# Late adjacency products in the first pass of a two-layer graph kernel

## The diff under test

Pass 1 gets a third kind of product. In steps after a chunk is ready, up to two late products of (chunk, quad of four groups) run at the end of a step: the chunk's blocks of the four groups, stored before the chunk was ready, are loaded back from DRAM into one of two slots, TensorE multiplies them (192 columns) into `mid_bank`, and VectorE adds the result to the quad's sums, which are loaded from DRAM and stored there again. Steps in which `mid_bank` serves the node update take none. Pass 2 multiplies only chunks that neither `direct` nor a late product has done; it now begins every batch with the stored sums. The direct products' batches are paired by quad, the adjacency is one tensor, and `put` on VectorE loads both start registers ahead of its wait. The builds are unchanged. QUAD is 4, LATE (slots for blocks) 2, BACK (slots for sums) 4.

```diff
@@ -135,9 +138,44 @@
     SUMMED = [min(GROUPS, -int(-(CN * (c + 1) + SLACK) // per_group) + 1) for c in range(CHUNKS)]
     READY = [SUMMED[c] + 6 for c in range(CHUNKS)]
 
+    QUADS = GROUPS // QUAD
+    GAP = 4
+
     def ready_for(b):
 
-        return sum(READY[c] <= 2 * b + 2 for c in range(CHUNKS - 1))
+        first = b // 2 * 2 if b // 2 < QUADS else b
+        return sum(READY[c] <= 2 * first + 2 for c in range(CHUNKS - 1))
+
+
+
+    waiting = [(c, q) for c in range(CHUNKS - 1) for q in range(QUADS) if c >= ready_for(2 * q)]
+    LATE_AT, LATE_STEP, LATE_FRONT = {}, [], []
+    late_of = [[] for _ in range(QUADS)]
+    for s in range(GROUPS):
+        LATE_AT[s] = []
+        if any(SUMMED[c] <= s < SUMMED[c] + GAP for c in range(CHUNKS)):
+            continue
+        while waiting and len(LATE_AT[s]) < 2:
+            c, q = waiting[0]
+            if s < max(READY[c], QUAD * q + QUAD + 3):
+                break
+            waiting.pop(0)
+            n = len(LATE_STEP)
+            assert not late_of[q] or LATE_STEP[late_of[q][-1]] + 3 <= s
+            LATE_FRONT.append(late_of[q][-1] if late_of[q] else None)
+            late_of[q].append(n)
+            LATE_STEP.append(s)
+            LATE_AT[s].append((n, c, q))
+
+    LATE_QUAD = [q for s in range(GROUPS) for _, _, q in LATE_AT[s]]
+
+    def late_by(s):
+
+        return sum(at < s for at in LATE_STEP)
+
+    def multiplied(b):
+
+        return ready_for(b) + (len(late_of[b // 2]) if b // 2 < QUADS else 0)
 
     def direct_upto(b):
 
@@ -145,7 +183,7 @@
 
     def pieces(b):
 
-        low = ready_for(b)
+        low = multiplied(b)
         first = [(low, low + 1)] if low % 2 else []
         return first + [(c, c + 2) for c in range(low + low % 2, CHUNKS, 2)]
 
@@ -154,8 +192,11 @@
 
     table1 = nc.dram_tensor("table1", (N, D), F32, kind="Internal").ap()
     table2 = nc.dram_tensor("table2", (N, D), F32, kind="Internal").ap()
-    adjacency = [nc.dram_tensor(f"adjacency{h}", (HALF[h], P, ROW), F32, kind="Internal").ap() for h in range(2)]
-    partial = nc.dram_tensor("partial", (BATCHES, P, COLS), F32, kind="Internal").ap()
+    adjacency = nc.dram_tensor("adjacency", (GROUPS, P, ROW), F32, kind="Internal").ap()
+    partial = nc.dram_tensor("partial", (P, BATCHES * COLS), F32, kind="Internal").ap()
+    QCOLS = QUAD * GC
+    CW = BLK * GC
+    assert all(multiplied(b) > 0 for b in range(BATCHES))
 
     with ExitStack() as ctx:
         def sb(name, shape, dt=F32):
...
@@ -254,7 +295,15 @@
         place_hot = bld[:, 896:896 + 4 * W].rearrange("p (s c) -> p s c", s=2)
         iota_key = sb("iota_key", [P, KEYS], F16)
         iota_lo = sb("iota_lo", [P, P, 4], F16)
-        s_stage = sb("s_stage", [P, 2, COLS])
+
+        assert STAGE * ROW + 2 * COLS + 2 * QCOLS <= 10 * GE
+        s_stage = stage[:, STAGE * ROW:STAGE * ROW + 2 * COLS].rearrange("p (s c) -> p s c", s=2)
+
+        late_piece = sb("late_piece", [P, LATE, QUAD * CW])
+        late_own = sb("late_own", [P, 2, QCOLS])
+        late_sum = [late_own[:, 0, :], late_own[:, 1, :]] + [
+            stage[:, STAGE * ROW + 2 * COLS + i * QCOLS:STAGE * ROW + 2 * COLS + (i + 1) * QCOLS] for i in range(2)]
+        assert len(late_sum) == BACK
 
         ident = sb("ident", [P, P])
...
@@ -466,29 +525,51 @@
 
                 skip = ready_for(g // 2) * BLK * GC
                 sp.wait_ge(tile_kept, (g + 1) * T)
-                dram, at = kept_group(g)
-                sp.dma_start(dram[at, :, skip:ROW], stage[:, g % STAGE * ROW + skip:(g % STAGE + 1) * ROW]
+                sp.dma_start(adjacency[g, :, skip:ROW], stage[:, g % STAGE * ROW + skip:(g % STAGE + 1) * ROW]
                              ).then_inc(adj_stored[g % STAGE], 16)
 
             def store_partial(b):
                 n = direct_upto(b)
                 sp.wait_ge(direct_kept, n)
-                sp.dma_start(partial[b, :, :], s_stage[:, n % 2, :]).then_inc(s_stored[n % 2], 16)
+                sp.dma_start(sums_of(b, 1), s_stage[:, n % 2, :]).then_inc(s_stored[n % 2], 16)
+
+            def load_late(n, c, q, fresh):
+
+                if fresh:
+                    for slot in range(STAGE):
+                        sp.wait_ge(adj_stored[slot], 16 * (q + 1))
+                wait_count(sp, late_done, n - LATE + 1)
+                sp.dma_start(late_piece[:, n % LATE, :].rearrange("p (g w) -> p g w", g=QUAD),
+                             adjacency[QUAD * q:QUAD * q + QUAD, :, c * CW:(c + 1) * CW].rearrange("g p w -> p g w")
+                             ).then_inc(late_loaded[n % LATE], 16)
+                front = LATE_FRONT[n]
+                if front is not None:
+                    sp.wait_ge(late_stored[front % BACK], 16 * (front // BACK + 1))
+                elif ready_for(2 * q):
+                    for b in (2 * q, 2 * q + 1):
+                        i = direct_upto(b)
+                        sp.wait_ge(s_stored[i % 2], 16 * ((i + 1) // 2))
+                if front is not None or ready_for(2 * q):
+                    if n >= BACK:
+                        sp.wait_ge(late_stored[n % BACK], 16 * (n // BACK))
+                    sp.dma_start(late_sum[n % BACK], sums_of(2 * q, 2)).then_inc(late_back[n % BACK], 16)
+
+            def store_late(n, q):
+                sp.wait_ge(late_kept, n + 1)
+                sp.dma_start(sums_of(2 * q, 2), late_sum[n % BACK]).then_inc(late_stored[n % BACK], 16)
 
             def load_partial(b):
-                n = direct_upto(b) - 1
-                if n >= SLOTS:
+                if b >= SLOTS:
                     sp.wait_ge(piece_used, FIRST_PIECE[b - SLOTS + 1])
-                sp.dma_start(s_back[:, n % SLOTS, :], partial[b, :, :]).then_inc(s_loaded[n % SLOTS], 16)
+                sp.dma_start(s_back[:, b % SLOTS, :], sums_of(b, 1)).then_inc(s_loaded[b % SLOTS], 16)
 
             def load_piece(b, n, low, high):
                 slot = n % PIECES
                 if n >= PIECES:
                     sp.wait_ge(piece_used, n - PIECES + 1)
                 width = (high - low) * BLK * GC
-                dram, at = kept_group(2 * b)
                 sp.dma_start(piece[:, slot, 0:2 * width].rearrange("p (g w) -> p g w", g=2),
-                             dram[at:at + 2, :, low * BLK * GC:high * BLK * GC].rearrange("g p w -> p g w")).then_inc(piece_loaded[slot], 16)
+                             adjacency[2 * b:2 * b + 2, :, low * CW:high * CW].rearrange("g p w -> p g w")).then_inc(piece_loaded[slot], 16)
 
             def store_out(c, slot):
                 wait_step(sp, out_staged, c)
...
@@ -504,8 +585,12 @@
                         b = s // 2 - 2
                         if b < BATCHES and ready_for(b):
                             store_partial(b)
+                    for n, c, q in LATE_AT.get(s - 1, []):
+                        store_late(n, q)
                     if SLOTS <= s + 4 < GROUPS:
                         load_ea(s + 4, s % TWO)
+                    for n, c, q in LATE_AT.get(s + 1, []):
+                        load_late(n, c, q, q not in LATE_QUAD[:n])
 
             def fast_end():
...
@@ -514,10 +599,11 @@
                 for s in range(2):
                     n = direct_upto(BATCHES - 1)
                     sp.wait_ge(s_stored[s], 16 * sum(i % 2 == s for i in range(1, n + 1)))
+                for s in range(BACK):
+                    sp.wait_ge(late_stored[s], 16 * len(range(s, len(LATE_STEP), BACK)))
                 chunk = 0
                 for b in range(BATCHES):
-                    if ready_for(b):
-                        load_partial(b)
+                    load_partial(b)
                     for i, (low, high) in enumerate(pieces(b)):
                         load_piece(b, FIRST_PIECE[b] + i, low, high)
...
@@ -962,9 +1048,25 @@
                 if half == 1:
                     last.then_inc(direct_done, 1)
 
+            def late(s):
+
+                for i, (n, c, q) in enumerate(LATE_AT.get(s, [])):
+                    if i == 0:
+                        wait_count(pe, late_kept, n)
+                        wait_count(pe, x1_made, sum(SUMMED[k] < s for k in range(CHUNKS)))
+                    pe.wait_ge(h2_staged, c + 1)
+                    pe.wait_ge(late_loaded[n % LATE], 16 * (n // LATE + 1))
+                    held = late_piece[0:NP, n % LATE, :].rearrange("p (g h c) -> p g h c", g=QUAD, c=GC)
+                    for h in range(BLK):
+                        last = pe.matmul(half_of(mid_bank, h)[:, i * QCOLS:(i + 1) * QCOLS],
+                                         h2[:, (c * BLK + h) * D:(c * BLK + h + 1) * D], held[:, :, h, :],
+                                         start=(h < 2), stop=(h >= BLK - 2))
+                    last.then_inc(late_done, 1)
+
             def make_g(c, half):
                 cols = (0, SPLIT * NP) if half == 0 else (SPLIT * NP, CN)
                 if half == 0:
+                    wait_count(pe, late_kept, late_by(SUMMED[c]))
```

(48 more changed lines are left out.)

## The program it belongs to

```python
# x: 6250x64; 206,250 edges (src, dst sorted), edge_attr: 206250x64
h = relu(layernorm(x))
m = relu(concat(h[src], edge_attr) @ W1 + b1) @ W2 + b2
agg = segment_sum(m, dst, 6250)
x = x + relu(concat(h, agg) @ U1 + c1) @ U2 + c2
h = relu(layernorm(x))
x = x + segment_sum(h[src] * edge_weight[:, None], dst, 6250)
```

## Where the time went without the edit

| | |
|---|---|
| median of 3 runs | 2671.53 us (2670.55 to 2677.78) |
| profiled execution | 2670.9 us, span 2669.0 us |
| TensorE matmul busy | 2054.8 us (77%) |
| VectorE, ScalarE busy | 1312.7 us (49%), 974.2 us (37%) |
| GpSimd busy | 1698.9 us (64%), of it 1656.6 us indirect gathers |
| direct products (L960), pass 2 products (L1032) | 4230 and 5870 matmul records |
| chain that ended last | GpSimd 62%, "issue" 19%, DMA 9%, PE 9% |

### Its profile

One profiled execution on the slowest core, in us unless ns is written; L12 is line 12 of the kernel. 1 busy time (PEld: TensorE's weight loads), 2 busy tenths in 40 slices (PEclk: granted clock), 3 DMA queues, 4 the chain that ended last, 5 costly groups with the idle time before them and its releaser, 6 DMA issues.

```text
span 2669.0 us, 57208 instructions
## 1 busy us (share of the span) xinstructions
PE 2054.8 (77%) x21651; PEld 1750.0 (66%) x21651; DVE 1312.7 (49%) x4334; ACT 974.2 (37%) x2419; POOL 1698.9 (64%) x1659
## 2 busy tenths in 40 slices
PE   5756666767776776777777778877888888999998
PEld 5555555656655665656666666666677767878886
DVE  6655555555555555546555555555555651111122
ACT  3334344444444444434444434444444431000111
POOL 6777777777777777777777777777777771000000
PEclk9988878888888888888988888889889889999997
DMA  3454545454444444444334333333333226999995
GB/s 88 129 181 160 165 154 170 153 169 140 140 142 146 129 132 133 119 118 126 108 108 113 96 96 94 96 84 85 74 79 77 65 60 239 401 377 385 365 355 154
DMA packets 422423, 414.27 MB, mean 155 GB/s; under 512 B 288562, under 2 KB 374178, under 8 KB 416000
## 3 DMA queue, kind: packets, MB, share of 16 engines
q1 hardware_dynamic: 369348, 354.89, 38.4%
q0 software_dynamic: 52064, 53.17, 10.6%
q10 hardware_dynamic: 732, 2.48, 0.4%
HBM read 258.64 MB, written 151.74 MB: 154 GB/s over the span
## 4 chain that ended last, share of the span: by engine, by line
POOL 62%; issue 19%; DMA 9%; PE 9%; DVE 1%; SPq 0%; DVEq 0%; ACT 0%; POOLq 0%
POOL rows L608 62%; DMA stage<-adjacency 8%; PE pair L1032 4%; PE pair L1039 1%; PE pair L1022 1%; PE pair L864 1%; PE pair L1045 1%; DMA x_all<-in_x_dram 1%; SPq L490 0%; PE pair L852 0%; DVEq L1363 0%; PE pair L960 0%; PE pair L1053 0%; DVE nodes L1368 0%; DVE mean L1140 0%
## 5 line engine op out<-in xcount | busy, mean ns | idle before, releaser
L608 POOL DMA_INDIRECT rows<-table,idx x1616 | 1656.6, 1025 | 512.1 <-issue 492.2
L721 ACT COPY stage<-pair 128x300 f32<-128x300 f32 x1616 | 622.5, 413 | 692.0 <-PE pair L946 689.8
L946 PE MATMUL pair<-bld 128*128 128x300 bf16 x4848 | 815.9, 316 | 4.5 <-DVE bld L1329 4.5
L923 PE MATMUL pair<-w1b,rings 128*128 128x128 f32 x1616 | 311.8, 353 | 535.4 <-DVE rings L1305 535.1
L923 PEld LDWEIGHTS pair<-w1b,rings 128*128 128x128 f32 x1616 | 264.7, 248 | 592.6 <-DVE rings L1305 592.0
L946 PEld LDWEIGHTS pair<-bld 128*128 128x128 bf16 x4848 | 552.7, 120 | 135.8 <-DVE bld L1329 7.9
L1329 DVE TENSOR_TENSOR bld<-bld,part 128x512 bf16<-128x512 bf16 x1212 | 433.8, 413 | 0.0
L1323 DVE TENSOR_TENSOR bld<-iota_lo,lo 128x512 bf16<-128x512 f16 x404 | 172.7, 428 | 468.4 <-PE pair L946 465.8
L1325 DVE TENSOR_SCALAR bld<-iota_key,key 128x300 bf16<-128x300 f16 x1616 | 383.1, 300 | 0.0
L1305 DVE TENSOR_TENSOR rings<-rows,pair 128x512 f32<-128x512 f32 x202 | 138.6, 686 | 468.3 <-DMA rows<-table,idx 468.0
L1032 PE MATMUL pair<-stage,h 125*64 125x96 f32 x5870 | 298.8, 253 | 26.1 <-DMA stage<-adjacency 23.3
(11 more groups left out here) (131 smaller groups left out, 782.5 us busy)
## 6 DMA issues: line engine op xcount, KB each, us to landing
stage<-adjacency SPq DMA_DIRECT2D x270, 480.0 KB, 9.4
rings<-in_edge_attr_dram SPq DMA_DIRECT2D x202, 256.0 KB
adjacency<-stage SPq DMA_DIRECT2D x28, 1200.0 KB
rows<-table,idx POOLq DMA_INDIRECT x1616
adjacency<-stage SPq DMA_DIRECT2D x20, 1080.0 KB
adjacency<-stage SPq DMA_DIRECT2D x20, 960.0 KB
adjacency<-stage SPq DMA_DIRECT2D x20, 840.0 KB
adjacency<-stage SPq DMA_DIRECT2D x20, 720.0 KB
```

What stands on the lines that cost most here:

```text
L608: pool.indirect_dma_start(out=rows[:, slot, t, :], out_offset=None, in_=table, in_offset=bass.IndirectOffsetOnAxis(ap=idx[:, g, t:t + 1], ...
L721: act.copy(tiles[:, g % STAGE, :, t * WT:(t + 1) * WT], build_bank[i % 3][:, 0:KEYS].rearrange("p (h w) -> p h w", w=WT)).then_inc(tile_ke ...
L923: last = pe.matmul(bank[:, a * P:(a + 1) * P], eaT[:, slot, a, :], w1b2[:, :], start=True, stop=True)
L946: last = pe.matmul(build_bank[i % 3][:, 0:KEYS], hot_w[q % 2][k][:, :, u], hot_key[q % 2][:, u, :], start=(k == 0), stop=(k == PARTS - 1))
```

## On the chip

Change in run time: -3.0%.

The kernel after takes 2593.22 us, median of eight runs (2588.84 to 2603.26), against 2673.39 us (2670.55 to 2678.30) for the kernel before, timed beside it. The ratio is 0.9702, 95% interval 0.9685 to 0.9718: 80 us less, where about 176 us less was predicted. The time lies 8 us above the stated range.

A forecast was written before the change was run, and what follows sets the result against it. GpSimd's gathers were taken to bound pass 1, and VectorE's chain of two sums pass 2 after the change. 2671.5 us less 203 for pass 2 plus 25 for lengthening gave about 2,495 us, range 2,440 to 2,585.

The forecast's parts named there:

- GpSimd's gathers set it: Pass 1: GpSimd issues gathers without a break, 152 in the 200 us stretch, a group of eight taking 10.5 us.
- the late products fit into TensorE's wait for gathered rows: Pass 1: a step with two late products costs TensorE 1.9 us, about its idle time of 1.8 us a group.
- blocks loaded back: Pass 1, opposing case: late piece loads stall TensorE 2.5 us in about 105 steps, giving 2,730 us; chance of slower 0.07.
- 94 were reckoned: Pass 1: direct records at 47 ns each, doubled for twice the columns, make a ten-record late product about 0.95 us.
- The 25 us allowed for lengthening: Pass 1: 25 us added to the forecast time for steps that overrun and waits for loads.
- 207 products moved: Pass 2 to pass 1: 207 products, 414 of 587 chunk-batches, move; 173 stay, about 1.7 a batch.
- The queues' share in pass 2: End of the kernel: moved loads leave it, where they took the queues' whole time, share 1.04.
- about 2.1 us a batch: Pass 2: at around two chunks a batch, 101 batches take 212 us in place of roughly 415, 203 us less.
- the chain through VectorE's two sums: Pass 2: the floor is placing product, two dependent VectorE sums and back, about 2.1 us a batch.
- 77 VectorE instructions, three a batch: Last stretch of pass 2 before the change: these in roughly 54 us before the tail gave about 2.1 us a batch.

## Afterwards

### Why the prediction was wrong

The main cause of the measured outcome: the change removed 7 in 10 of the chunk products of pass 2, and what is left there runs at half of TensorE's clock. The granted clock was 0.50 in all of pass 2 (2240 to 2580 us, TensorE 339.1 of 340 us busy) where it had been 0.99 (2240 to 2630 us before). With extra products, of no use to the output, in the first 22 batches of pass 2 alone, the clock came back and the kernel took 2516.92 us in place of 2593.22: 76 us less with more work. With the old order of VectorE's placing on top it took 2507.61 us.

- Pass 1, right in its length. The prediction said that GpSimd's gathers set it and that the late products fit into TensorE's wait for gathered rows. GpSimd's last gather started at 2204.1 us, against 2211.1 before, and TensorE stalled 0.2 us in all for blocks loaded back. A late record took 107 ns where 94 were reckoned. The wait gave only 13.2 of the 29.9 us that the late products took in a 200 us stretch (34.4 us before, 21.2 after); most of the rest came with a higher granted clock (0.95 against 0.89), at which TensorE's other groups took less time and which the prediction had not reckoned with. With the late work left out altogether the kernel took 2601.38 us, not less than 2593.22. The 25 us allowed for lengthening did not arise; they made the miss smaller.
- The work left in pass 2, right: 207 products moved (2,070 records), and 1,730 of 5,870 chunk records stayed. The queues' share in pass 2 fell from 1.02 to 0.51.
- The step that failed: "about 2.1 us a batch", 212 us for 101 batches of pass 2. The prediction took the chain through VectorE's two sums for what sets a batch once TensorE has less to do, read its length off the end of the kernel before, and left TensorE's clock out. Measured, at the half clock, a one-chunk batch took 2.91 us and a two-chunk batch 3.56 us, all of it TensorE's own time. 29 and 72 of them make 84 + 256 = 340 us. The 128 us of difference, less the 25 us that pass 1 did not need, is 103 us; the miss was 98 us. The remaining 5 us were not traced.
- The 128 us have two parts, by an estimate from these runs. With the clock held up by extra products ahead of them, a two-chunk batch took 2.46 us and waited 0.40 us in it for VectorE's sums. So at the full clock the chain does set a batch, as predicted, but at 2.46 us and not 2.1, which is 36 us over 101 batches. The other 92 us are the clock.
- Where the 2.1 us came from: 77 VectorE instructions, three a batch, were set against 54 us. But all 77 belong to a stretch of 69 us; 66 of them lie in its first 54 us, and that gives 2.45 us a batch. Even this is a mix of two clock levels. The granted clock of the whole stretch was 0.79: full down to its last batches and 0.50 in them, where only one chunk was left (the identity product took 0.46 us at 2636.92 us and 0.74 us at 2640.05 us). A two-chunk batch took 2.26 us in it and a one-chunk batch at the half clock 2.91 us. The row was there to warn of the clock.
- Why it stays down: at the turn of the passes TensorE waits 1.5 us for stored sums and 1.8 us for the last features, and the clock falls in both kernels. Before, it was back within 6 us of the first chunk products (2233 to 2238 us), which came as 160 records in a row. After, single chunks between small products keep TensorE occupied at the half clock and do not bring it back. Two-chunk batches can keep a full clock if they enter with one, as the run with work added ahead of them alone shows (1.00 granted from 2300 to 2480 us), but did not restore it.
- What was ruled out: busier late steps of pass 1 as the reason for the low clock (without late products it was 0.50 as well, and with extra work in every batch of pass 2 it was 1.00 behind the same pass 1); the new order of VectorE's placing (put back alone: 2590.65 us); and the pause between the passes as the only way to lose the clock (in the kernel before it fell in the one-chunk batches at the end, behind no wait of TensorE longer than 0.55 us). At the full clock the new order does cost: a two-chunk batch took 2.46 us with it and 2.28 us without, since TensorE waited 0.40 us instead of 0.20 for the sums.

The Trainium skill, page "TensorE: Matmul & The Clock Gate", Part 1, says that the half clock is the default and that activity releases it. The rise before, behind 160 records in a row, and the fall in the pause of both kernels agree with it. By the same rule a TensorE that is busy throughout pass 2 should have been given the full clock, and here the measurement differs and decides: with 339.1 of 340 us busy in the profile's sense the clock was 0.50 throughout.

What stays open: what in the make-up of a batch decides. The runs tell only that batches of one chunk lost the clock (at the end of the kernel before, and at the end of both kernels with work added in the first 22 batches), that batches of two can keep it, and that batches of four or ten restored it. Removing the pause between the passes was not tried.

### What to carry to other kernels

When a change thins a stage that TensorE fills, price what remains at both clock levels, and look in the trace before for a place that is already that thin; its clock column is the forecast. Take a count and a time of a rate from the same stretch. Look at the first work behind a pause above all: if it is thin, the clock may not come back, and moving work out of a stage can give back a large part of what it saves, as it did here. And where an engine is the bound only because of its clock, shortening another engine's chain shows nothing until the clock is up.

### What the runs showed of the hardware that was not expected

- Adding work made the kernel faster: 2,310 more matmul records in pass 2 took it from 2593.22 to 2552.49 us, since the clock went from 0.50 to 1.00.
- The clock can stay at the half level for 340 us while TensorE's records show it busy for 339.1 us of them. The busy share does not tell the two levels apart; the duration of one group does (twenty records 1.05 or 1.87 us).
- Two register loads on VectorE in a row, ahead of its first sum, left 1.17 us of idle time there; with one load ahead of each sum 0.54 and 0.57 us stood. From the end of the compare to the end of the second sum that is 1.69 us (in the kernel with work added in the first 22 batches) against 1.49 us (in the kernel before, both at the full clock). Loading registers early made the chain longer. By the program, the wait that the loads were to run under is over by then: the compare just ahead has waited for the same placing product. The second load now also stands ahead of the first sum, and no longer partly in the time in which the second sum waits for the first.
